# Layer 1 of a two-layer graph kernel: small row steps placed one by one between VectorE's large passes, and ScalarE's bent quarter ahead of a count

## The chip, the cores and the metric

The kernel runs on one core of one Trainium2 chip. The metric is the device time of one execution in microseconds, taken as the median of several runs.

## The reference

The input x has 8192 rows of 128 features, and adj is a dense 8192 x 8192 matrix of 0 and 1 with the diagonal set. Layer 0 takes, for every row, the maximum of x over the row's neighbours. Layer 1 is graph attention with a threshold. All of it is float32. Cut to what is computed:

```python
def _L0_gnn_ref(X, adj):                       # max over the neighbours
    vals = jnp.max(jnp.where(mrows[:, :, None], X[None, :, :], neg), axis=1)
...
def _L1_gnn_ref(input, W, a, adj, M):          # THR = 1e-4, ALPHA = 0.2, NEG = -1e9, M = N = 8192
    h = input @ W
    e = jax.nn.leaky_relu((h[:M] @ a_src)[:, None] + (h @ a_dst)[None, :], negative_slope=ALPHA)
    valid = (adj[:M] > 0) & (h.sum(axis=1) != 0)[None, :]
    att = jax.nn.softmax(jnp.where(valid, e, NEG), axis=1)
    att = jnp.where(valid, att, 0.0)
    L = valid.sum(axis=1).astype(h.dtype)
    top = att.max(axis=1)
    attention = jnp.where(att >= THR, att, 0.0) * L[:, None]
    attention = jnp.where((top > THR)[:, None], attention, 0.0)
    h_prime = attention @ h
    return jax.nn.elu(h[:M] + h_prime)

x = _layernorm(x + _L0_gnn_ref(x, adj), axis=-1)
x = _layernorm(x + _L1_gnn_ref(x, L1_gnn_W, L1_gnn_a, adj, 8192), axis=-1)
```

## The kernel before

Layer 0 fills roughly the first two thirds of the span and is not touched. Layer 1 takes the 8192 rows in 64 tiles (`t`) of 128 rows, and every tile's 8192 columns in four pieces (`k`) of 2048. For each piece VectorE opens the logits (leaky relu, `columns`, first pass), closes them (subtracts the penalty of missing edges and takes the row maximum, second pass), and, once ScalarE has taken the exponential, clears what lies under the threshold (`threshold`); ScalarE counts the edges (`count`), takes the exponentials (`exps`), copies transposed weights out of PSUM (`take_turned`) and makes the relu part of the fourth piece (`bend`); TensorE transposes the weights (`turn`) and multiplies them with the hidden rows (`mix`), in eight runs a tile. A period of VectorE works on three tiles at once: the logits of tiles t and t+1, the threshold of tile t-1 and the finish (elu, residual, norm) of tile t-2. All engines run in program order and meet at counting semaphores; a small row step of VectorE that reads the result of the one before waits on a semaphore for it. `pen` holds two pieces, and the penalty of piece n is loaded once piece n-2 has been counted.

Of the kernel before, what the change touches and what calls it, by code (L numbers as in the profile page):

```python
# [6 lines left out]
ALU = mybir.AluOpType  # L7
ACT = mybir.ActivationFunctionType
AX_X = mybir.AxisListType.X
# [17 lines left out]
THR = 0.0001  # L27
# [4 lines left out]
TINY = 1.0e-30  # L32
# [3 lines left out]
def resnorm_graph_kernel(nc, x, adj, W, a, out):  # L36
    N, F = x.shape
# [21 lines left out]
    with ctx:  # L59
# [175 lines left out]
        waits_carried = sem("waits_carried")  # L235

        THR_STEPS = 8
        FIN_A, FIN_B = 2, 5
        QT = NT // 4
        RUNS = N // WIDE  # L240
        HALF = RUNS // PIECES
# [5 lines left out]
        def carry(eng):  # L247

            eng.sem_inc(waits_carried, 1)
# [16 lines left out]
        def _(sp):  # L266
            for s, credit in ((groups_done, 1), (picks_ready, 1), (pair_kept[0], 1), (pair_kept[1], 1),
                              (solo_kept, 1), (maxima_kept, 1), (x_maxed, 1)):
                sp.sem_inc(s, credit)
            for s, credit in ((turned, 2 * RUNS), (turned_out, 2), (mixed, 2), (counted, 2)):  # L270
                sp.sem_inc(s, credit)

            def load_adj(c, g, t):
# [135 lines left out]
        def _(act):  # L409
# [167 lines left out]
                               ACT.Copy).then_inc(turned_out, 1)  # L577

            def elu(t):
                act.wait_ge(fin_step, (FIN_A + FIN_B) * t + FIN_A)  # L580
                act.activation(t_p[:, :], t_e[:, :], ACT.Exp).then_inc(elu_exp, 1)

            def act_period(t, par, old, cur, new):

                if old:
                    take_turned(t - 1, 0)
                if cur:
                    count(t, par, 3)
                if old:
                    take_turned(t - 1, 1)  # L590
                if cur:
                    exps(t, par, 0)
                if old:
                    take_turned(t - 1, 2)
                if cur:
                    exps(t, par, 1)
                if old:
                    take_turned(t - 1, 3)
                if new:
                    count(t + 1, 1 - par, 0)  # L600
                if cur:
                    exps(t, par, 2)
                if old:
                    take_turned(t - 1, 4)
                if old >= 2:
                    elu(t - 2)
                if old:
                    take_turned(t - 1, 5)
                if new:
                    count(t + 1, 1 - par, 1)  # L610
                if cur:
                    exps(t, par, 3)
                if old:
                    take_turned(t - 1, 6)
                    take_turned(t - 1, 7)
                if new:
                    count(t + 1, 1 - par, 2)
                    bend(t + 1, 1 - par)

            for k in range(3):  # L620
                count(0, 0, k)
# [198 lines left out]
        def _(dve):  # L820
# [221 lines left out]
            dve.tensor_scalar(dlow[:, :], dcol[:, 0:N - PW], ALPHA, None, ALU.mult).then_inc(low_ready, 1)  # L1042
            dve.wait_ge(low_ready, 1)

            def columns(t, par, k):

                n = PIECES * t + k
                piece = slice(k * PW, (k + 1) * PW)
# [1 line left out]
                if k < PIECES - 1:  # L1050
                    dve.wait_ge(turned, RUNS * t + HALF * (k + 1))
                    carry(dve)
                    dve.scalar_tensor_tensor(w, dcol[:, piece], s_all[:, bass.ds(t, 1)], dlow[:, piece],  # L1053
                                             ALU.add, ALU.max).then_inc(leaky_ready, 1)
                else:
                    dve.wait_ge(bent_ready, t + 1)
                    carry(dve)
                    dve.scalar_tensor_tensor(w, dcol[:, piece], ALPHA, w, ALU.mult, ALU.add  # L1058
                                             ).then_inc(leaky_ready, 1)
                dve.wait_ge(leaky_ready, n + 1)  # L1060
                dve.wait_ge(pen_in[k % 2], 32 * t + 16 * (k // 2) + 16)
                carry(dve)
                dve.tensor_tensor_reduce(w, w, pen[:, k % 2, :], 1.0, FLOOR,  # L1063
                                         ALU.subtract, ALU.max, dmax4[:, par, k:k + 1]).then_inc(logit_ready, 1)

            def shift(t, par):

                dve.wait_ge(logit_ready, PIECES * (t + 1))
                dve.tensor_reduce(col[:, par, 0:1], dmax4[:, par, :], AX_X, ALU.max).then_inc(dmax_ready, 1)
                dve.wait_ge(dmax_ready, t + 1)  # L1070
                dve.tensor_scalar(col[:, par, 2:3], col[:, par, 0:1], NO_LOGIT, -1.0, ALU.max, ALU.mult
                                  ).then_inc(shift_ready, 1)

            def row_step(t, n, ins):

                ins.then_inc(thr_step, 1)
                dve.wait_ge(thr_step, THR_STEPS * t + n)

            def totals(t, par):

                dve.wait_ge(exp_done, PIECES * (t + 1))
                row_step(t, 1, dve.tensor_reduce(col[:, par, 3:4], sum4[:, par, :], AX_X, ALU.add))
                row_step(t, 2, dve.tensor_scalar(col[:, par, 4:5], col[:, par, 3:4], TINY, THR, ALU.max, ALU.mult))

            def threshold(par, k):

                w = wts[:, par, k * PW:(k + 1) * PW]
                dve.scalar_tensor_tensor(w, w, col[:, par, 4:5], w, ALU.is_ge, ALU.mult).then_inc(thr_done, 1)  # L1088

            def factor(t, par):  # L1090

                def cl(n):
                    return col[:, par, n:n + 1]

                row_step(t, 3, dve.tensor_scalar(cl(3), cl(3), TINY, None, ALU.max))
                row_step(t, 4, dve.reciprocal(cl(5), cl(3)))
                row_step(t, 5, dve.scalar_tensor_tensor(cl(6), cl(5), THR, cl(5), ALU.is_gt, ALU.mult))
                dve.wait_ge(counted, PIECES * (t + 1) + 2)
                row_step(t, 6, dve.tensor_reduce(cl(7), cnt4[:, par, :], AX_X, ALU.add))

                row_step(t, 7, dve.tensor_scalar(cl(9), cl(7), 0.5, 0.5 * N, ALU.mult, ALU.add))
                row_step(t, 8, dve.tensor_tensor(cl(8), cl(6), cl(9), ALU.mult))
                assert THR_STEPS == 8

            def finish_a(t, par):

                s = (FIN_A + FIN_B) * t
                dve.wait_ge(mixed, RUNS * (t + 1) + 2)
                dve.scalar_tensor_tensor(t_y[:, :], ps[:, 6 + par, 0:OUT], col[:, par, 8:9], hid[:, t, :],
                                         ALU.mult, ALU.add).then_inc(fin_step, 1)  # L1110
                dve.wait_ge(fin_step, s + 1)
                dve.tensor_scalar(t_e[:, :], t_y[:, :], 0.0, None, ALU.min).then_inc(fin_step, 1)

            def finish_b(t):

                done = [FIN_A]
                x1 = nodes[:, bass.ds(t * P, P)]

                def step(ins):
                    done[0] += 1  # L1120
                    ins.then_inc(fin_step, 1)
                    dve.wait_ge(fin_step, (FIN_A + FIN_B) * t + done[0])

                dve.wait_ge(elu_exp, t + 1)
                step(dve.scalar_tensor_tensor(t_q[:, :], t_y[:, :], 0.0, t_p[:, :], ALU.max, ALU.add))
                carry(dve)
                step(dve.scalar_tensor_tensor(t_q[:, :], t_q[:, :], -1.0, x1, ALU.add, ALU.add,
                                              accum_out=mean[:, 0:1]))
                step(dve.tensor_scalar(mean[:, 1:2], mean[:, 0:1], 1.0 / F, None, ALU.mult))
                carry(dve)  # L1130
                step(dve.tensor_scalar(x1, t_q[:, :], mean[:, 1:2], None, ALU.subtract))
                carry(dve)
                step(dve.scalar_tensor_tensor(t_y[:, :], x1, 1.0, x1, ALU.mult, ALU.mult,
                                              accum_out=var_all[:, bass.ds(t, 1)]))
                assert done[0] == FIN_A + FIN_B

            def dve_period(t, par, old, cur, new):

                if old:
                    totals(t - 1, 1 - par)  # L1140
                    threshold(1 - par, 0)
                if cur:
                    columns(t, par, 3)
                    shift(t, par)
                if old:
                    factor(t - 1, 1 - par)
                    threshold(1 - par, 1)
                if new:
                    columns(t + 1, 1 - par, 0)
                if old:  # L1150
                    threshold(1 - par, 2)
                if new:
                    columns(t + 1, 1 - par, 1)
                if old >= 2:
                    finish_a(t - 2, par)
                if old:
                    threshold(1 - par, 3)
                if new:
                    columns(t + 1, 1 - par, 2)
                if old >= 2:  # L1160
                    finish_b(t - 2)

            for k in range(3):
                columns(0, 0, k)
            dve_period(0, 0, 0, True, True)
            dve_period(1, 1, 1, True, True)
            with dve.Fori(1, NT // 2 - 1) as i:
# [2 lines left out]
            dve_period(NT - 2, 0, 2, True, True)  # L1170
            dve_period(NT - 1, 1, 2, True, False)
            dve_period(NT, 0, 2, False, False)
            finish_a(NT - 1, 1)
            finish_b(NT - 1)
            dve.tensor_scalar(std_all[:, :], var_all[:, :], 1.0 / F, EPS, ALU.mult, ALU.add
                              ).then_inc(end_step, 1)
            dve.wait_ge(std_ready, 1)
# [27 lines left out]
```

## Time and profile before

| what | us |
|---|---|
| median of 3 runs | 7085.51 (7084.53 to 7097.02) |
| the profiled execution, its own time | 7090.82 |
| span of the profiled execution | 7089.1 |
| busy in the span: PE / VectorE / ScalarE | 5840.8 / 6175.2 / 4921.4 |
| 4900 to 6950 us (Layer 1), busy PE / VectorE / ScalarE of 2050 | 1456.1 / 1848.2 / 1546.6 |
| the same stretch, idle of VectorE ahead of the fourth piece's opening pass, which waited for ScalarE | 58.5 (59 times) |
| the same stretch, idle of VectorE ahead of the closing passes | 61.2 (236 times) |

Busy time is the union of an engine's instructions; the rest of a stretch is idle time or time between instructions. The granted TensorE clock over the stretch was 0.88 of full speed. In rows of the trace L1053 and L1058 are the opening passes, L1063 the closing pass, L1088 the threshold, L1109 to L1133 the finish, L1082 to L1102 the row steps, and on ScalarE L556 is the bent piece, L562 the count, L569 the exponentials, L576 the copy of transposed weights.

### The profile page before, as it was taken

Reading aid. Unit: us, or ns where it says so; the run is one execution under the profiler, and the core shown is the slowest. Engines: PE = TensorE matmul, PEld = TensorE weight load, DVE = VectorE, ACT = ScalarE, POOL = GpSimd, SP = SyncE. Lnnn points to the kernel's source line nnn. Section 1 sums busy time; section 2 is a strip of 40 time slices with the busy share of each in tenths; the row PEclk is TensorE's granted clock in tenths of the full one; section 3 lists DMA queues with packets and bytes.
Section 4 is the critical chain, followed back from the end, with each engine's and each line's share of the span. In section 5 each row is a group of like instructions: output and inputs, shape, how many; then the busy total and the mean of one; then the engine's idle time right before and its main releaser. Section 6 shows DMA issues by size and latency. Waiting matters only on the chain.

```text
span 7089.1 us, 124937 instructions
## 1 busy us (share of the span) xinstructions
PE 5840.8 (82%) x34583; PEld 3506.3 (49%) x34583; DVE 6175.2 (87%) x7121; ACT 4921.4 (69%) x7980; POOL 5.8 (0%) x34
## 2 busy tenths in 40 slices
PE   4998989989889989999999899964776777777676
PEld 2444434444444444444444344433766667667666
DVE  7988989888889888989999888856899998999987
ACT  6776757766667667767777676634777777777775
POOL 0000000000000000000000000000000000000000
PEclk9999999999999999999999999977888998888998
DMA  3333323333333333333333333312222122221221
GB/s 104 97 96 90 96 76 93 93 87 90 90 88 96 90 88 96 98 91 93 92 97 94 84 93 90 89 39 75 62 62 62 59 62 62 62 62 59 62 62 59
DMA packets 311457, 574.55 MB, mean 81 GB/s; under 512 B 35346, under 2 KB 169190, under 8 KB 310518
## 3 DMA queue, kind: packets, MB, share of 16 engines
q1 hardware_dynamic: 301988, 561.01, 28.4%
q8 instruction: 325, 5.32, 0.3%
q10 hardware_dynamic: 8658, 4.23, 0.3%
q14 instruction: 486, 3.98, 0.2%
HBM read 422.60 MB, written 141.43 MB: 80 GB/s over the span
## 4 chain that ended last, share of the span: by engine, by line
PE 50%; DVE 26%; issue 16%; ACT 5%; DVEq 3%; ACTq 0%; DMA 0%; SPq 0%
PE ps L665 38%; DVE best L894 8%; DVE wts L1053 4%; PE ps L805 3%; DVE wts L1088 3%; DVE best L911 3%; PE ps L657 2%; PE ps L648 2%; DVE wts L1058 2%; PE ps L797 2%; ACT pen L562 2%; ACT wts L556 2%; DVEq L920 1%; DVE wts L1063 1%; DVE best L902 1%
## 5 line engine op out<-in xcount | busy, mean ns | idle before, releaser
L665 PE MATMUL ps<-sel_all,parts 128*128 128x512 bf16 x15600 | 3786.9, 382 | 203.0 <-DVE best L894 178.4
L894 DVE TENSOR_TENSOR best<-best,ps 128x1024 f32<-128x1024 f32 x2048 | 2481.2, 1216 | 174.0 <-PE ps L665 128.6
L665 PEld LDWEIGHTS ps<-sel_all,parts 128*128 128x128 bf16 x15600 | 1464.8, 99 | 1890.9 <-DVE best L894 337.8
L437 ACT ACTIVATE code<-ps 128x512 bf16<-128x512 f32 x1050 | 623.8, 594 | 1243.3 <-PE ps L657 1114.0
L797 PE MATMUL ps<-identf,wts 128*128 128x128 f32 x4096 | 592.9, 296 | 674.3 <-DVE wts L1088 673.1
L805 PE MATMUL ps<-hid,wT 128*128 128x128 f32 x8192 | 1060.7, 288 | 1.8 <-ACT wT L576 1.0
L805 PEld LDWEIGHTS ps<-hid,wT 128*128 128x128 f32 x8192 | 1028.2, 205 | 6.3 <-ACT wT L576 5.9
L797 PEld LDWEIGHTS ps<-identf,wts 128*128 128x128 f32 x4096 | 504.9, 153 | 715.4 <-DVE wts L1088 608.8
L883 DVE TENSOR_SCALAR sel_all<-code,cap_k 128x2560 bf16<-128x2560 bf16 x833 | 734.3, 882 | 142.3 <-DVE best L911 100.4
L576 ACT ACTIVATE wT<-ps 128x1024 f32<-128x1024 f32 x512 | 520.6, 1018 | 324.2 <-PE ps L805 283.5
L438 ACT ACTIVATE sel_all<-ps,edge 128x512 bf16<-128x512 f32 x1050 | 713.4, 679 | 0.0
L432 ACT ACTIVATE adj_t<-ps 128x512 bf16<-128x512 bf16 x1050 | 614.2, 585 | 120.7 <-PE ps L648 120.0
L902 DVE TENSOR_TENSOR best<-best,ps 128x512 f32<-128x512 f32 x1024 | 697.0, 681 | 0.0
L425 ACT ACTIVATE pen_o<-adj_i,big 128x635 bf16<-128x635 int32 x844 | 693.6, 822 | 0.0
L562 ACT ACTIVATE pen<-wts,half 128x2048 bf16<-128x2048 f32 x256 | 512.0, 2000 | 252.4 <-DVE dmax L1063 252.4
L1063 DVE CUSTOM_DVE_ANT_0 wts<-wts,pen 128x2048 f32<-128x2048 f32 x256 | 587.0, 2293 | 65.9 <-DVE wts L1053 48.7
L420 ACT ACTIVATE adj_b<-adj_i 128x635 bf16<-128x635 int32 x844 | 615.5, 729 | 0.0
L1088 DVE SCALAR_TENSOR_TENSOR wts<-wts,col 128x2048 f32<-128x2048 f32 x256 | 601.1, 2349 | 4.6
L569 ACT ACTIVATE wts<-wts,col 128x2048 f32<-128x2048 f32 x256 | 511.1, 1996 | 0.0
L648 PEld LDWEIGHTS ps<-ident,adj_b 128*128 128x128 bf16 x4200 | 325.2, 99 | 365.7 <-issue 102.8
L648 PE MATMUL ps<-ident,adj_b 128*128 128x128 bf16 x4200 | 414.0, 222 | 103.7 <-issue 69.4
L1053 DVE SCALAR_TENSOR_TENSOR wts<-dcol,s_all,dlow 128x2048 f32<-128x2048 f32 x192 | 450.3, 2345 | 0.2 <-DVE dlow L1042 0.2
(134 smaller groups left out, 2814.6 us busy)
## 6 DMA issues: line engine op xcount, KB each, us to landing
adj_i<-in_adj SPq DMA_DIRECT2D x848, 317.5 KB, 3.3
pen_scratch<-pen_o SPq DMA_DIRECT2D x844, 158.8 KB, 3.3
pen<-pen_scratch SPq DMA_DIRECT2D x256, 512.0 KB, 3.8
m_x<-in_x SPq DMA_DIRECT2D x16, 256.0 KB, 2.7
dcol<-d_scratch SPq DMA_DIRECT2D x1, 4096.0 KB, 12.2
out_x<-x_all SPq DMA_DIRECT2D x4, 1024.0 KB, 7.5
x_all<-in_x ACTq DMA_DIRECT2D x13, 280.0 KB, 3.9
counts<-code SPq DMA_DIRECT2D x209, 5.0 KB
```

Source lines behind the costliest of these rows:

```text
L425: act.activation(pen_o[:, t, :], adj_i[:, t, :], ACT.Relu, bias=big[:, 0:1], scale=-BIG).then_inc(pen_made, 1)
L438: act.activation(first[:, three_apart[g], q, :], ps_c[:, :], ACT.Relu, bias=edge[:, 0:1]).then_inc(first_ready, 1)
L648: last = pe.transpose(ps_t[:, h + t * P:h + (t + 1) * P], adj_b[:, two_apart[g], t, q, :], ident[:, :])
L665: last = pe.matmul(dst, parts[:, part, blk, :], picked, start=(part == 0), stop=(part == 2))
L797: last = pe.transpose(ps[:, 2 * ring[j] + i // 4, (i % 4) * P:(i % 4 + 1) * P], wts[:, par, b * P:(b + 1) * P], identf[:, :])
L805: last = pe.matmul(po[par], wT[:, j % 2, i * P:(i + 1) * P], hid[:, b, :], start=(b == 0), stop=(b == NT - 1))
L883: dve.tensor_scalar(sel[:, k - 1, :, :], code[:, three_apart[g], :, :], cap_k[:, k:k + 1], 128.0 - k, ALU.min, ALU.is_equal).then_inc(sel_ ...
L894: dve.tensor_tensor(acc, acc, got, ALU.max).then_inc(pair_kept[p], 1)
L902: dve.tensor_tensor(best[:, 4, :], best[:, 4, :], ps_g[:, 4, :], ALU.max).then_inc(solo_kept, 1)
L1053: dve.scalar_tensor_tensor(w, dcol[:, piece], s_all[:, bass.ds(t, 1)], dlow[:, piece], ALU.add, ALU.max).then_inc(leaky_ready, 1)
L1063: dve.tensor_tensor_reduce(w, w, pen[:, k % 2, :], 1.0, FLOOR, ALU.subtract, ALU.max, dmax4[:, par, k:k + 1]).then_inc(logit_ready, 1)
L1088: dve.scalar_tensor_tensor(w, w, col[:, par, 4:5], w, ALU.is_ge, ALU.mult).then_inc(thr_done, 1)
```

## The change

On VectorE the opening and the closing pass become two functions, so that other work can stand between them. The row steps (eight a tile) and the finish (seven steps a tile) become functions of a step number; each waits, when its turn comes, for the step that it depends on, and no longer right behind the step that it follows. The period places them one by one between the large passes. A credit of 1 on `fin_step` stands for the work ahead of the first tile. On ScalarE the order of a period changes: the second copy of transposed weights goes ahead of the fourth count, the counts of the next tile's pieces 0 and 1 move behind an exponential each, the elu moves ahead, and `bend` of the next tile goes ahead of its third count. The same operations on the same operands run on every engine.

```diff
--- before.py
+++ after.py
@@ -235,7 +235,7 @@
         waits_carried = sem("waits_carried")
 
         THR_STEPS = 8
-        FIN_A, FIN_B = 2, 5
+        FIN = 7
         QT = NT // 4
         RUNS = N // WIDE
         HALF = RUNS // PIECES
@@ -267,7 +267,7 @@
             for s, credit in ((groups_done, 1), (picks_ready, 1), (pair_kept[0], 1), (pair_kept[1], 1),
                               (solo_kept, 1), (maxima_kept, 1), (x_maxed, 1)):
                 sp.sem_inc(s, credit)
-            for s, credit in ((turned, 2 * RUNS), (turned_out, 2), (mixed, 2), (counted, 2)):
+            for s, credit in ((turned, 2 * RUNS), (turned_out, 2), (mixed, 2), (counted, 2), (fin_step, 1)):
                 sp.sem_inc(s, credit)
 
             def load_adj(c, g, t):
@@ -577,18 +577,16 @@
                                ACT.Copy).then_inc(turned_out, 1)
 
             def elu(t):
-                act.wait_ge(fin_step, (FIN_A + FIN_B) * t + FIN_A)
+                act.wait_ge(fin_step, FIN * t + 3)
                 act.activation(t_p[:, :], t_e[:, :], ACT.Exp).then_inc(elu_exp, 1)
 
             def act_period(t, par, old, cur, new):
 
                 if old:
                     take_turned(t - 1, 0)
+                    take_turned(t - 1, 1)
                 if cur:
                     count(t, par, 3)
-                if old:
-                    take_turned(t - 1, 1)
-                if cur:
                     exps(t, par, 0)
                 if old:
                     take_turned(t - 1, 2)
@@ -596,26 +594,27 @@
                     exps(t, par, 1)
                 if old:
                     take_turned(t - 1, 3)
+                if old >= 2:
+                    elu(t - 2)
+                if cur:
+                    exps(t, par, 2)
+                if old:
+                    take_turned(t - 1, 4)
                 if new:
                     count(t + 1, 1 - par, 0)
+                if old:
+                    take_turned(t - 1, 5)
                 if cur:
-                    exps(t, par, 2)
-                if old:
-                    take_turned(t - 1, 4)
-                if old >= 2:
-                    elu(t - 2)
-                if old:
-                    take_turned(t - 1, 5)
+                    exps(t, par, 3)
+                if old:
+                    take_turned(t - 1, 6)
                 if new:
                     count(t + 1, 1 - par, 1)
-                if cur:
-                    exps(t, par, 3)
-                if old:
-                    take_turned(t - 1, 6)
+                if old:
                     take_turned(t - 1, 7)
                 if new:
+                    bend(t + 1, 1 - par)
                     count(t + 1, 1 - par, 2)
-                    bend(t + 1, 1 - par)
 
             for k in range(3):
                 count(0, 0, k)
@@ -1042,7 +1041,7 @@
             dve.tensor_scalar(dlow[:, :], dcol[:, 0:N - PW], ALPHA, None, ALU.mult).then_inc(low_ready, 1)
             dve.wait_ge(low_ready, 1)
 
-            def columns(t, par, k):
+            def open_columns(t, par, k):
 
                 n = PIECES * t + k
                 piece = slice(k * PW, (k + 1) * PW)
@@ -1057,111 +1056,157 @@
                     carry(dve)
                     dve.scalar_tensor_tensor(w, dcol[:, piece], ALPHA, w, ALU.mult, ALU.add
                                              ).then_inc(leaky_ready, 1)
+
+            def close_columns(t, par, k):
+
+                n = PIECES * t + k
+                w = wts[:, par, k * PW:(k + 1) * PW]
                 dve.wait_ge(leaky_ready, n + 1)
                 dve.wait_ge(pen_in[k % 2], 32 * t + 16 * (k // 2) + 16)
                 carry(dve)
                 dve.tensor_tensor_reduce(w, w, pen[:, k % 2, :], 1.0, FLOOR,
                                          ALU.subtract, ALU.max, dmax4[:, par, k:k + 1]).then_inc(logit_ready, 1)
 
-            def shift(t, par):
+            def row_max(t, par):
 
                 dve.wait_ge(logit_ready, PIECES * (t + 1))
                 dve.tensor_reduce(col[:, par, 0:1], dmax4[:, par, :], AX_X, ALU.max).then_inc(dmax_ready, 1)
+
+            def shift(t, par):
+
                 dve.wait_ge(dmax_ready, t + 1)
                 dve.tensor_scalar(col[:, par, 2:3], col[:, par, 0:1], NO_LOGIT, -1.0, ALU.max, ALU.mult
                                   ).then_inc(shift_ready, 1)
 
-            def row_step(t, n, ins):
-
-                ins.then_inc(thr_step, 1)
-                dve.wait_ge(thr_step, THR_STEPS * t + n)
-
-            def totals(t, par):
-
-                dve.wait_ge(exp_done, PIECES * (t + 1))
-                row_step(t, 1, dve.tensor_reduce(col[:, par, 3:4], sum4[:, par, :], AX_X, ALU.add))
-                row_step(t, 2, dve.tensor_scalar(col[:, par, 4:5], col[:, par, 3:4], TINY, THR, ALU.max, ALU.mult))
-
-            def threshold(par, k):
+            def row_step(t, n, par):
+
+                def cl(i):
+                    return col[:, par, i:i + 1]
+
+                if n == 1:
+                    dve.wait_ge(exp_done, PIECES * (t + 1))
+                    dve.tensor_reduce(cl(3), sum4[:, par, :], AX_X, ALU.add).then_inc(thr_step, 1)
+                elif n == 2:
+                    dve.wait_ge(thr_step, THR_STEPS * t + 1)
+                    dve.tensor_scalar(cl(4), cl(3), TINY, THR, ALU.max, ALU.mult).then_inc(thr_step, 1)
+                elif n == 3:
+                    dve.wait_ge(thr_step, THR_STEPS * t + 2)
+                    dve.tensor_scalar(cl(3), cl(3), TINY, None, ALU.max).then_inc(thr_step, 1)
+                elif n == 4:
+                    dve.wait_ge(counted, PIECES * (t + 1) + 2)
+                    dve.tensor_reduce(cl(7), cnt4[:, par, :], AX_X, ALU.add).then_inc(thr_step, 1)
+                elif n == 5:
+                    dve.wait_ge(thr_step, THR_STEPS * t + 3)
+                    dve.reciprocal(cl(5), cl(3)).then_inc(thr_step, 1)
+                elif n == 6:
+                    dve.wait_ge(thr_step, THR_STEPS * t + 4)
+                    dve.tensor_scalar(cl(9), cl(7), 0.5, 0.5 * N, ALU.mult, ALU.add).then_inc(thr_step, 1)
+                elif n == 7:
+                    dve.wait_ge(thr_step, THR_STEPS * t + 5)
+                    dve.scalar_tensor_tensor(cl(6), cl(5), THR, cl(5), ALU.is_gt, ALU.mult).then_inc(thr_step, 1)
+                else:
+                    dve.wait_ge(thr_step, THR_STEPS * t + 7)
+                    dve.tensor_tensor(cl(8), cl(6), cl(9), ALU.mult).then_inc(thr_step, 1)
+
+            def threshold(t, par, k):
 
                 w = wts[:, par, k * PW:(k + 1) * PW]
+                if k == 0:
+                    dve.wait_ge(thr_step, THR_STEPS * t + 2)
                 dve.scalar_tensor_tensor(w, w, col[:, par, 4:5], w, ALU.is_ge, ALU.mult).then_inc(thr_done, 1)
 
-            def factor(t, par):
-
-                def cl(n):
-                    return col[:, par, n:n + 1]
-
-                row_step(t, 3, dve.tensor_scalar(cl(3), cl(3), TINY, None, ALU.max))
-                row_step(t, 4, dve.reciprocal(cl(5), cl(3)))
-                row_step(t, 5, dve.scalar_tensor_tensor(cl(6), cl(5), THR, cl(5), ALU.is_gt, ALU.mult))
-                dve.wait_ge(counted, PIECES * (t + 1) + 2)
-                row_step(t, 6, dve.tensor_reduce(cl(7), cnt4[:, par, :], AX_X, ALU.add))
-
-                row_step(t, 7, dve.tensor_scalar(cl(9), cl(7), 0.5, 0.5 * N, ALU.mult, ALU.add))
-                row_step(t, 8, dve.tensor_tensor(cl(8), cl(6), cl(9), ALU.mult))
-                assert THR_STEPS == 8
-
-            def finish_a(t, par):
-
-                s = (FIN_A + FIN_B) * t
-                dve.wait_ge(mixed, RUNS * (t + 1) + 2)
-                dve.scalar_tensor_tensor(t_y[:, :], ps[:, 6 + par, 0:OUT], col[:, par, 8:9], hid[:, t, :],
-                                         ALU.mult, ALU.add).then_inc(fin_step, 1)
-                dve.wait_ge(fin_step, s + 1)
-                dve.tensor_scalar(t_e[:, :], t_y[:, :], 0.0, None, ALU.min).then_inc(fin_step, 1)
-
-            def finish_b(t):
-
-                done = [FIN_A]
+            def finish(t, n, par):
+
                 x1 = nodes[:, bass.ds(t * P, P)]
-
-                def step(ins):
-                    done[0] += 1
-                    ins.then_inc(fin_step, 1)
-                    dve.wait_ge(fin_step, (FIN_A + FIN_B) * t + done[0])
-
-                dve.wait_ge(elu_exp, t + 1)
-                step(dve.scalar_tensor_tensor(t_q[:, :], t_y[:, :], 0.0, t_p[:, :], ALU.max, ALU.add))
-                carry(dve)
-                step(dve.scalar_tensor_tensor(t_q[:, :], t_q[:, :], -1.0, x1, ALU.add, ALU.add,
-                                              accum_out=mean[:, 0:1]))
-                step(dve.tensor_scalar(mean[:, 1:2], mean[:, 0:1], 1.0 / F, None, ALU.mult))
-                carry(dve)
-                step(dve.tensor_scalar(x1, t_q[:, :], mean[:, 1:2], None, ALU.subtract))
-                carry(dve)
-                step(dve.scalar_tensor_tensor(t_y[:, :], x1, 1.0, x1, ALU.mult, ALU.mult,
-                                              accum_out=var_all[:, bass.ds(t, 1)]))
-                assert done[0] == FIN_A + FIN_B
+                if n == 1:
+                    dve.wait_ge(mixed, RUNS * (t + 1) + 2)
+                    dve.wait_ge(thr_step, THR_STEPS * (t + 1))
+                    dve.wait_ge(fin_step, FIN * t + 1)
+                    carry(dve)
+                    dve.scalar_tensor_tensor(t_y[:, :], ps[:, 6 + par, 0:OUT], col[:, par, 8:9], hid[:, t, :],
+                                             ALU.mult, ALU.add).then_inc(fin_step, 1)
+                elif n == 2:
+                    dve.wait_ge(fin_step, FIN * t + 2)
+                    dve.tensor_scalar(t_e[:, :], t_y[:, :], 0.0, None, ALU.min).then_inc(fin_step, 1)
+                elif n == 3:
+                    dve.wait_ge(elu_exp, t + 1)
+                    dve.scalar_tensor_tensor(t_q[:, :], t_y[:, :], 0.0, t_p[:, :], ALU.max, ALU.add
+                                             ).then_inc(fin_step, 1)
+                elif n == 4:
+                    dve.wait_ge(fin_step, FIN * t + 4)
+                    carry(dve)
+                    dve.scalar_tensor_tensor(t_q[:, :], t_q[:, :], -1.0, x1, ALU.add, ALU.add,
+                                             accum_out=mean[:, 0:1]).then_inc(fin_step, 1)
+                elif n == 5:
+                    dve.wait_ge(fin_step, FIN * t + 5)
+                    dve.tensor_scalar(mean[:, 1:2], mean[:, 0:1], 1.0 / F, None, ALU.mult).then_inc(fin_step, 1)
+                elif n == 6:
+                    dve.wait_ge(fin_step, FIN * t + 6)
+                    carry(dve)
+                    dve.tensor_scalar(x1, t_q[:, :], mean[:, 1:2], None, ALU.subtract).then_inc(fin_step, 1)
+                else:
+                    dve.wait_ge(fin_step, FIN * t + 7)
+                    carry(dve)
+                    dve.scalar_tensor_tensor(t_y[:, :], x1, 1.0, x1, ALU.mult, ALU.mult,
+                                             accum_out=var_all[:, bass.ds(t, 1)]).then_inc(fin_step, 1)
 
             def dve_period(t, par, old, cur, new):
 
-                if old:
-                    totals(t - 1, 1 - par)
-                    threshold(1 - par, 0)
+                prev, out_of = 1 - par, old >= 2
+                if old:
+                    row_step(t - 1, 1, prev)
+                    row_step(t - 1, 2, prev)
+                    threshold(t - 1, prev, 0)
                 if cur:
-                    columns(t, par, 3)
+                    open_columns(t, par, 3)
+                if old:
+                    for n in range(3, 7):
+                        row_step(t - 1, n, prev)
+                if cur:
+                    close_columns(t, par, 3)
+                if old:
+                    row_step(t - 1, 7, prev)
+                if cur:
+                    row_max(t, par)
+                if old:
+                    row_step(t - 1, 8, prev)
+                if cur:
                     shift(t, par)
                 if old:
-                    factor(t - 1, 1 - par)
-                    threshold(1 - par, 1)
+                    threshold(t - 1, prev, 1)
+                if out_of:
+                    finish(t - 2, 1, par)
                 if new:
-                    columns(t + 1, 1 - par, 0)
-                if old:
-                    threshold(1 - par, 2)
+                    open_columns(t + 1, prev, 0)
+                if out_of:
+                    finish(t - 2, 2, par)
+                if old:
+                    threshold(t - 1, prev, 2)
                 if new:
-                    columns(t + 1, 1 - par, 1)
-                if old >= 2:
-                    finish_a(t - 2, par)
-                if old:
-                    threshold(1 - par, 3)
+                    close_columns(t + 1, prev, 0)
+                    open_columns(t + 1, prev, 1)
+                if out_of:
+                    finish(t - 2, 3, par)
+                if old:
+                    threshold(t - 1, prev, 3)
+                if out_of:
+                    finish(t - 2, 4, par)
                 if new:
-                    columns(t + 1, 1 - par, 2)
-                if old >= 2:
-                    finish_b(t - 2)
+                    close_columns(t + 1, prev, 1)
+                if out_of:
+                    finish(t - 2, 5, par)
+                if new:
+                    open_columns(t + 1, prev, 2)
+                if out_of:
+                    finish(t - 2, 6, par)
+                if new:
+                    close_columns(t + 1, prev, 2)
+                if out_of:
+                    finish(t - 2, 7, par)
 
             for k in range(3):
-                columns(0, 0, k)
+                open_columns(0, 0, k)
+                close_columns(0, 0, k)
             dve_period(0, 0, 0, True, True)
             dve_period(1, 1, 1, True, True)
             with dve.Fori(1, NT // 2 - 1) as i:
@@ -1170,8 +1215,9 @@
             dve_period(NT - 2, 0, 2, True, True)
             dve_period(NT - 1, 1, 2, True, False)
             dve_period(NT, 0, 2, False, False)
-            finish_a(NT - 1, 1)
-            finish_b(NT - 1)
+            for n in range(1, FIN + 1):
+                finish(NT - 1, n, 1)
+            dve.wait_ge(fin_step, FIN * NT + 1)
             dve.tensor_scalar(std_all[:, :], var_all[:, :], 1.0 / F, EPS, ALU.mult, ALU.add
                               ).then_inc(end_step, 1)
             dve.wait_ge(std_ready, 1)
```

## Rows read from the trace of the kernel before

**Rows 1.** Timeline of VectorE, 5500 to 5600 us: start, duration, engine, line, operation, tiles.

```profile
5513.31 2.35 DVE L1088 SCALAR_TENSOR_TENSOR wts<-wts,col 128x2048 f32<-128x2048 f32 x1
...
5544.88 0.28 DVE L1125 SCALAR_TENSOR_TENSOR t_q<-t_y,t_p 128x128 f32<-128x128 f32 x1
...
5547.75 2.35 DVE L1088 SCALAR_TENSOR_TENSOR wts<-wts,col 128x2048 f32<-128x2048 f32 x1
5550.80 2.29 DVE L1058 SCALAR_TENSOR_TENSOR wts<-dcol,wts 128x2048 f32<-128x2048 f32 x1 [0.70 <-ACT wts L556]
...
5557.20 2.35 DVE L1088 SCALAR_TENSOR_TENSOR wts<-wts,col 128x2048 f32<-128x2048 f32 x1
...
5581.37 2.35 DVE L1088 SCALAR_TENSOR_TENSOR wts<-wts,col 128x2048 f32<-128x2048 f32 x1
```

**Rows 2.** Timeline of ScalarE, the same stretch: the next tile's first count.

```profile
5567.91 1.99 ACT L562 ACTIVATE pen<-wts,half 128x2048 bf16<-128x2048 f32 x1
```

**Rows 3.** The page's DMA issues: count, KB each, median us to landing.

```profile
pen<-pen_scratch SPq DMA_DIRECT2D x256, 512.0 KB, 3.8
```

More of the change, by code:

```diff
@@ L598, in act_period @@
                     take_turned(t - 1, 3)
-                if new:
-                    count(t + 1, 1 - par, 0)
+                if old >= 2:
+                    elu(t - 2)
                 if cur:
@@ L604, in act_period @@
                     take_turned(t - 1, 4)
-                if old >= 2:
-                    elu(t - 2)
+                if new:
+                    count(t + 1, 1 - par, 0)
                 if old:
                     take_turned(t - 1, 5)
-                if new:
-                    count(t + 1, 1 - par, 1)
                 if cur:
@@ L614, in act_period @@
                     take_turned(t - 1, 6)
+                if new:
+                    count(t + 1, 1 - par, 1)
+                if old:
                     take_turned(t - 1, 7)
                 if new:
+                    bend(t + 1, 1 - par)
                     count(t + 1, 1 - par, 2)
-                    bend(t + 1, 1 - par)
             for k in range(3):
@@ L1163, in _ @@
+                if new:
+                    open_columns(t + 1, prev, 2)
+                if out_of:
+                    finish(t - 2, 6, par)
+                if new:
+                    close_columns(t + 1, prev, 2)
+                if out_of:
+                    finish(t - 2, 7, par)
             for k in range(3):
-                columns(0, 0, k)
+                open_columns(0, 0, k)
+                close_columns(0, 0, k)
             dve_period(0, 0, 0, True, True)
```

## The prediction

> VectorE sets the pace of Layer 1. Its threshold pass of piece 0 comes back after 34.4 and 33.6 us, about 34.0 us a tile [rows 1], of which the twelve large passes fill some 27.5. The change takes nothing from those passes; it takes the seams between them.
>
> The terms, per tile. The fourth opening waits 0.7 to 1.2 us for ScalarE's bent piece [rows 1]; with the bend ahead of a 2 us count that wait goes: 0.9. From that opening to the threshold of piece 1 it took 6.4 us [rows 1]; with the row steps in the shadow of the two passes I estimate 5.1: 1.3. From the finish's third step to the next threshold it took 2.4 to 2.9 us [rows 1]; spread out, the same steps should cost about 1.4: 1.2. Two openings and closings that are no longer neighbours lose their wait of 0.3 each: 0.6. Together 4.0, a period of 30.0 us.
>
> Something is given back. The first count of the next tile, which started 10.7 us behind the threshold of piece 1 [rows 1, 2], now stands behind elu, an exponential and a copy, so it ends about 15.8 us behind it. Only then is the penalty of piece 2 loaded, 3.8 us [rows 3], and lands near 19.8, while VectorE would want it at 19.3. ScalarE's chain through the bend is nearly as tight. I give back 0.5: a period of 30.5, and 3.5 us times 64 tiles is 224 us. The rest of the program stays. That makes 6860 us.
>
> The strongest way to a slower time: the later count and penalty, or an elu that comes late, hold VectorE for over 4 us in each tile, which ends near 7110 us.
>
> I predict 6860 us, with a range of 6810 to 6940. The chances are 0.95 for faster, 0.02 for within 0.2% and 0.03 for slower.

## The result, and the profile after

| | median us | ratio to before, 95% interval |
|---|---|---|
| before | 7091.27 (7084.53 to 7098.12) | |
| after | 6890.11 (6883.86 to 6897.15) | 0.9712 (0.9701 to 0.9724) |

The change saves 201.2 us, 3.14 us for each of the 64 tiles of Layer 1. All of it comes from Layer 1: its first opening pass starts at 4860.87 us in the trace of before and at 4861.94 us in the trace of after, and from there to the end of the span it is 2228.2 against 2024.3 us.

The page of the kernel after, its first line and the busy times, then the transfer of the penalty:

```profile
span 6886.2 us, 124404 instructions
PE 5784.8 (84%) x34108; PEld 3478.1 (51%) x34583; DVE 6091.8 (88%) x7121; ACT 4918.2 (71%) x7980; POOL 5.8 (0%) x34
...
pen<-pen_scratch SPq DMA_DIRECT2D x256, 512.0 KB, 3.8
```

VectorE runs as many instructions as before (7121), and its large passes last as long as before. What shrank is what lies between them. The timeline of VectorE after, one period (start us, us, engine, line, operation, tiles; in brackets the idle time before it and what ended it). L1116 is the threshold, L1052 and L1057 are the openings, L1067 is the closing pass, L1126 to L1150 are the finish, L1088 to L1109 the row steps:

```profile
5520.03 2.35 DVE L1116 SCALAR_TENSOR_TENSOR wts<-wts,col 128x2048 f32<-128x2048 f32 x1
5522.30 2.28 DVE L1057 SCALAR_TENSOR_TENSOR wts<-dcol,wts 128x2048 f32<-128x2048 f32 x1
5524.50 0.14 DVE L1094 TENSOR_SCALAR col<-col 128x1 f32<-128x1 f32 x1
5524.57 0.14 DVE L1097 TENSOR_REDUCE col<-cnt 128x1 f32<-128x4 f32 x1
5524.68 0.16 DVE L1100 RECIPROCAL col<-col 128x1 f32<-128x1 f32 x1
5524.78 0.15 DVE L1103 TENSOR_SCALAR col<-col 128x1 f32<-128x1 f32 x1
5525.07 2.29 DVE L1067 CUSTOM_DVE_ANT_0 wts<-wts,pen 128x2048 f32<-128x2048 f32 x1
...
5527.67 2.34 DVE L1116 SCALAR_TENSOR_TENSOR wts<-wts,col 128x2048 f32<-128x2048 f32 x1
...
5539.32 0.29 DVE L1133 SCALAR_TENSOR_TENSOR t_q<-t_y,t_p 128x128 f32<-128x128 f32 x1
5539.52 2.35 DVE L1116 SCALAR_TENSOR_TENSOR wts<-wts,col 128x2048 f32<-128x2048 f32 x1
...
5544.27 2.35 DVE L1052 SCALAR_TENSOR_TENSOR wts<-dcol,s_all,dlow 128x2048 f32<-128x2048 f32 x1
5546.53 0.28 DVE L1146 TENSOR_SCALAR x_all<-t_q,mean 128x128 f32 x1
5548.11 2.29 DVE L1067 CUSTOM_DVE_ANT_0 wts<-wts,pen 128x2048 f32<-128x2048 f32 x1 [1.30 <-DMA pen<-pen_scratch]
...
5550.92 2.35 DVE L1116 SCALAR_TENSOR_TENSOR wts<-wts,col 128x2048 f32<-128x2048 f32 x1
```

These rows answer to [rows 1]. The period, threshold of piece 0 to threshold of piece 0, is 5550.92 - 5520.03 = 30.9 us here, and 30.7 us as the mean of the 58 whole periods from 4950 to 6750 us, where it was 34.0. The fourth opening (L1057) starts 2.27 us behind the threshold, with no wait for the bent piece. From it to the threshold of piece 1 it takes 5527.67 - 5522.30 = 5.4 us, where it was 6.25 to 6.4: four row steps run while the opening's result is still awaited. One new wait is there: the last closing pass stands for 1.30 us until the penalty of piece 2 has landed. This is one of the longer ones; the mean over the stretch is 1.11 us (66.7 us, 60 times, below).

The timeline of ScalarE after, the count that releases this penalty; the row answers to [rows 2]:

```profile
5541.57 2.00 ACT L562 ACTIVATE pen<-wts,half 128x2048 bf16<-128x2048 f32 x1
5543.47 0.20 ACT L562 ACTIVATION_READ_ACCUMULATOR pen<-wts,half 128x1 f32 x1
```

The count starts 13.9 us behind the threshold of piece 1 (10.7 us before) and ends 16.0 us behind it; the closing pass starts another 4.4 us later. The issue-to-landing median of the transfer is 3.8 us as before [rows 3].

The view of waits, Layer 1 from 4950 to 6800 us, after (engine, line, waited for: us in total, times, longest us):

```profile
PE ps L796 <- DVE wts L1116: 385.3, 120, 5.7
ACT wT L576 <- PE ps L804: 191.0, 61, 3.7
ACT pen L562 <- DVE dmax L1067: 104.6, 60, 1.8
DVE wts L1067 <- DMA pen<-pen_scratch: 66.7, 60, 1.7
DVE wts L1067 <- issue: 6.0, 29, 0.2
```

VectorE's one wait of size is that for the penalty, once a tile. On the page it is 74.6 us for the whole run, 1.17 us for each of the 64 tiles.

### The profile page after: what moved, and what is told of

It reads as the page before. It is cut to its first block, busy times and chain, and to the rows that moved or that the text cites. A ratio compares the mean times of both kernels' runs of the same rounds, so it can differ in the third digit from the quotient of the medians.

```text
span 6886.2 us, 124404 instructions
## 1 busy us (share of the span) xinstructions
PE 5784.8 (84%) x34108; PEld 3478.1 (51%) x34583; DVE 6091.8 (88%) x7121; ACT 4918.2 (71%) x7980; POOL 5.8 (0%) x34
## 4 chain that ended last, share of the span: by engine, by line
PE 60%; DVE 20%; issue 11%; ACT 5%; DVEq 3%; DMA 0%; ACTq 0%; SPq 0%; another core or an unknown queue 0%
PE ps L664 39%; PE ps L804 9%; DVE best L893 8%; PE ps L796 6%; DVE best L910 3%; PE ps L647 3%; PE ps L656 3%; DVE wts L1116 2%; DVE wts L1057 2%; ACT wts L556 2%; ACT wT L576 2%; DVEq L919 1%; ACT pen L562 1%; DVE best L901 1%; DVE sel_all L882 0%
## 5 line engine op out<-in xcount | busy, mean ns | idle before, releaser
L664 PE MATMUL ps<-sel_all,parts 128*128 128x512 bf16 x15136 | 3707.4, 383 | 220.4 <-DVE best L893 180.9
L804 PE MATMUL ps<-hid,wT 128*128 128x128 f32 x8192 | 1045.6, 285 | 43.4 <-ACT wT L576 43.4
L804 PEld LDWEIGHTS ps<-hid,wT 128*128 128x128 f32 x8192 | 1007.7, 201 | 55.2 <-ACT wT L576 55.2
L1067 DVE CUSTOM_DVE_ANT_0 wts<-wts,pen 128x2048 f32<-128x2048 f32 x256 | 586.3, 2290 | 86.5 <-DMA pen<-pen_scratch 74.6
L1116 DVE SCALAR_TENSOR_TENSOR wts<-wts,col 128x2048 f32<-128x2048 f32 x256 | 600.9, 2347 | 2.3
L1052 DVE SCALAR_TENSOR_TENSOR wts<-dcol,s_all,dlow 128x2048 f32<-128x2048 f32 x192 | 450.5, 2346 | 0.2 <-DVE dlow L1041 0.2
```

Of the source, the lines that this page charges most:

```text
L664: last = pe.matmul(dst, parts[:, part, blk, :], picked, start=(part == 0), stop=(part == 2))
L804: last = pe.matmul(po[par], wT[:, j % 2, i * P:(i + 1) * P], hid[:, b, :], start=(b == 0), stop=(b == NT - 1))
```

## Experiments

My theory was that the gain is VectorE's seams, that ScalarE's new order is needed to let VectorE have it, and that a part is given back through the late penalty. The rivals were that ScalarE's new order is the cause, and that the wait for the penalty is one for the transfer itself.

### VectorE's new order alone

ScalarE's period is that of before, except that its elu waits for the new number of finish steps.

```diff
                 if old:
                     take_turned(t - 1, 0)
+                if cur:
+                    count(t, par, 3)
+                if old:
                     take_turned(t - 1, 1)
                 if cur:
-                    count(t, par, 3)
                     exps(t, par, 0)
...
+                if new:
+                    count(t + 1, 1 - par, 0)
+                if cur:
+                    exps(t, par, 2)
+                if old:
+                    take_turned(t - 1, 4)
                 if old >= 2:
                     elu(t - 2)
-                if cur:
-                    exps(t, par, 2)
-                if old:
-                    take_turned(t - 1, 4)
...
                 if new:
+                    count(t + 1, 1 - par, 2)
                     bend(t + 1, 1 - par)
-                    count(t + 1, 1 - par, 2)
```

The count of the next tile's piece 1 goes back ahead of the fourth exponential as well.

> VectorE's new order with ScalarE's old order. My theory (the gain is VectorE's small steps leaving the seams, and ScalarE's order must fit it): the finish's third step now comes 11.7 us behind the threshold of piece 1, but in ScalarE's old order elu stands behind an exponential, a count and a copy and ends some 15.8 us behind it, so VectorE waits about 4 us for it, and about 1.5 to 2 us more for the bent piece: a period of 34 to 36 us, 7080 to 7220 us in all. If the two halves simply add and VectorE's interleaving is most of the gain: a period near 31.7 us, 6940 us. If ScalarE's order is what gained: near 7090 us, without a wait for elu.

Measured: 7306.73 us, ratio 1.0315 (1.0298 to 1.0332). The waits of VectorE in this kernel, 4950 to 6750 us:

```profile
DVE t_q L1134 <- ACT t_p L581: 240.3, 48, 5.1
DVE wts L1058 <- ACT wts L556: 126.0, 48, 3.1
```

The third finish step waits 5.0 us a tile for elu and the fourth opening 2.6 us for the bent piece. I had expected 4 and up to 2, so the time lies 87 us above my range; the waits are the ones that I had named. One part of the miss can be read: elu ends 16.7 us behind the threshold of piece 1 (mean of 47 periods), where I had taken 15.8 from a single period of the kernel before, whose mean is 16.4. The new order of VectorE alone makes the kernel 3% slower.

### VectorE's new order, and elu moved ahead

As above, but elu stands right behind the fourth copy of transposed weights. The diff is against the kernel above.

```diff
                 if old:
                     take_turned(t - 1, 3)
+                if old >= 2:
+                    elu(t - 2)
                 if new:
                     count(t + 1, 1 - par, 0)
...
-                if old >= 2:
-                    elu(t - 2)
```

> VectorE's new order, ScalarE's old order except that elu stands right behind the fourth copy. No wait for elu; the penalty of piece 2 comes early again, so the wait for it (1.17 us a tile in the changed kernel) goes; the bent piece ends about 26.3 us behind the threshold of piece 1 while the fourth opening is wanted at 24.5, so about 1.8 us of waiting for it comes back. My theory: a period of 31.5 to 32 us, 6925 to 6965 us. If the rest of ScalarE's reorder were the larger part of the gain: above 7000 us.

Measured: 6990.93 us, ratio 0.9866 (0.985 to 0.9883). The waits of VectorE, the same stretch:

```profile
DVE wts L1058 <- ACT wts L556: 139.3, 55, 2.8
DVE wts L1068 <- issue: 5.6, 27, 0.2
...
DVE t_q L1134 <- ACT t_p L581: 0.8, 4, 0.2
```

Moving this one short activation (0.31 us) is worth 316 us against the run without it. The wait for the penalty is gone, that for the bent piece is 2.5 us a tile where I had expected 1.8; the time is 26 us above my range. So VectorE's order with elu in its place brings 96 us, and the rest of ScalarE's reorder another 101. By the waits that is the bend: it takes 2.5 us a tile away, and the later count gives 1.1 back.

### The small steps together again

Only VectorE's order is changed back: every opening beside its closing, row steps 3 to 8 in a row, finish steps 3 to 7 in a row; finish steps 1 and 2 stay early.

```diff
                 if cur:
                     open_columns(t, par, 3)
-                if old:
-                    for n in range(3, 7):
-                        row_step(t - 1, n, prev)
-                if cur:
                     close_columns(t, par, 3)
-                if old:
-                    row_step(t - 1, 7, prev)
-                if cur:
                     row_max(t, par)
-                if old:
-                    row_step(t - 1, 8, prev)
-                if cur:
                     shift(t, par)
                 if old:
+                    for n in (3, 5, 7, 4, 6, 8):
+                        row_step(t - 1, n, prev)
+                    dve.wait_ge(thr_step, THR_STEPS * t)
                     threshold(t - 1, prev, 1)
...
                 if new:
                     open_columns(t + 1, prev, 2)
-                if out_of:
-                    finish(t - 2, 6, par)
-                if new:
                     close_columns(t + 1, prev, 2)
                 if out_of:
-                    finish(t - 2, 7, par)
+                    for n in range(3, FIN + 1):
+                        finish(t - 2, n, par)
+                    dve.wait_ge(fin_step, FIN * (t - 1) + 1)
```

> The changed kernel with VectorE's small steps put together again: row steps 3 to 8 in a row behind the shift, finish steps 3 to 7 in a row behind the last closing pass, each waiting right behind the one before, and every opening beside its closing; finish step 1 and 2 stay early and ScalarE's new order stays. My theory: the seams come back, 3.1 us a tile, and only the wait for the bent piece stays away; the penalty of piece 2 lands about as VectorE wants it: a period of 33.2 to 33.8 us, 7040 to 7075 us. If ScalarE's new order were the cause: within 20 us of 6890 us.

Measured: 7091.02 us, ratio 1.0007 (0.9998 to 1.0017): nothing is left of the gain. The groups of VectorE, 4950 to 6750 us (line, engine, operation, tiles, count, busy us, mean ns, then idle us before and its releasers):

```profile
L1067 DVE CUSTOM_DVE_ANT_0 wts<-wts,pen 128x2048 f32<-128x2048 f32 x212 | 486.0, 2292 | 107.5 <-DMA pen<-pen_scratch 67.8 <-DVE wts L1052 26.6 <-DVE wts L1057 13.2
...
L1057 DVE SCALAR_TENSOR_TENSOR wts<-dcol,wts 128x2048 f32<-128x2048 f32 x53 | 121.0, 2284 | 0.0
```

ScalarE's order alone removes the wait for the bent piece (0.0 us, 0.99 us a tile before) and brings one of 1.28 us a tile for the penalty (67.8 us in 53 tiles), so the two cancel. I had expected the penalty to land about as VectorE wants it, and so 16 to 51 us less time. The rival, ScalarE's order as the cause, is out.

### The finish steps together

Of VectorE's order only finish steps 3 to 7 go back to one place.

```diff
-                if out_of:
-                    finish(t - 2, 3, par)
                 if old:
                     threshold(t - 1, prev, 3)
-                if out_of:
-                    finish(t - 2, 4, par)
...
                 if out_of:
-                    finish(t - 2, 7, par)
+                    for n in range(3, FIN + 1):
+                        finish(t - 2, n, par)
```

> The changed kernel with finish steps 3 to 7 alone put in a row behind the last closing pass; row steps, the two early finish steps and ScalarE's order stay. With all steps together the kernel took 201 us more. If the gain is spread over the seams as the two traces read (finish 1.8 to 2.0 us a tile from the last closing pass to the next threshold, row steps 0.9 to 1.0, the rest pairs of passes): 115 to 130 us more than the changed kernel, 7005 to 7020 us. If the row steps behind the fourth piece were the larger part: under 6960 us.

Measured: 7032.44 us, ratio 0.9912 (0.9895 to 0.9928): 142 us more than the changed kernel, 2.2 us a tile, and 12 us above my range. The timeline of VectorE where the finish now stands:

```profile
5524.61 2.29 DVE L1067 CUSTOM_DVE_ANT_0 wts<-wts,pen 128x2048 f32<-128x2048 f32 x1 [1.88 <-DMA pen<-pen_scratch]
...
5527.34 0.29 DVE L1138 SCALAR_TENSOR_TENSOR t_q<-t_q,x_all 128x128 f32<-128x128 f32 x1 [0.23 <-DVE t_q L1133]
...
5528.49 0.29 DVE L1150 SCALAR_TENSOR_TENSOR t_y<-x_all 128x128 f32 x1 [0.23 <-DVE x_all L1146]
...
5529.40 2.35 DVE L1116 SCALAR_TENSOR_TENSOR wts<-wts,col 128x2048 f32<-128x2048 f32 x1
```

From the last closing pass to the next threshold it is 4.8 us, where the changed kernel has 2.8. And the wait for the penalty grows to 128.3 us in 55 tiles, 2.3 us each: without the small steps in front of it VectorE arrives earlier at a transfer that does not. The 12 us above my range come from there as well: the last closing pass starts 20.8 us behind the threshold of piece 1, where the changed kernel has 20.2 (means), since ScalarE's first copy behind TensorE's pause comes at 7.4 and not at 6.9 us and takes the count and its transfer along. So the place of the finish is the larger part of the 201 us: about 117 us (1.8 us a tile) by the longer way from the last closing pass to the threshold, the rest by the later penalty. The third opening and closing are neighbours again here too. 59 us are left for the row steps and the other pairs.

### The first count earlier

The changed kernel with the next tile's first count ahead of the third exponential.

```diff
                 if old >= 2:
                     elu(t - 2)
+                if new:
+                    count(t + 1, 1 - par, 0)
                 if cur:
                     exps(t, par, 2)
                 if old:
                     take_turned(t - 1, 4)
-                if new:
-                    count(t + 1, 1 - par, 0)
```

> The changed kernel with the next tile's first count put back ahead of the third exponential, nothing else. My theory: the penalty of piece 2 is loaded about 2.9 us sooner and lands before VectorE wants it, so its wait of 1.17 us a tile goes to under 0.1; the chain over the copies and the bent piece then sets the period at 29.8 to 30.1: 6820 to 6845 us. If the wait were for the transfer itself or for its queue, and not for the count that releases it: it stays near 1.2 us and the time near 6890 us.

Measured: 6882.48 us, ratio 0.9713 (0.9697 to 0.9729), 8 us less than the changed kernel and no clear difference. The waits of VectorE, 4950 to 6750 us:

```profile
DVE wts L1057 <- ACT wts L556: 50.8, 59, 0.9
DVE wts L1067 <- issue: 6.0, 29, 0.2
```

The wait for the penalty is gone, so it was one for the count and not for the transfer. The gain isn't there, because a wait of 0.86 us a tile for the bent piece took its place. The period is 30.7 us, where I had estimated 29.8 to 30.1 for that chain. ScalarE works without a gap from the first copy behind TensorE's pause to the end of the bend, 17.6 us in both kernels, but this copy comes 7.6 us behind the threshold of piece 1, and 6.9 us in the changed kernel (means of 58 periods each; 7.0 in the period shown). The windows view shows what TensorE did meanwhile (stretch, length, busy us and count of TensorE, weight loads, VectorE, ScalarE, GpSimd, then the granted clock, DMA share, GB/s); first this kernel, the pause, the transposes and the product, then the same three in the changed kernel:

```profile
5509.90:5515.88 5.98, 0.01 (x2) 0.01 (x1) 5.84 (x13) 4.52 (x6) 0.00 (x0) 0.83 0.29 88
5515.88:5517.60 1.72, 1.72 (x8) 1.72 (x9) 1.72 (x2) 1.42 (x2) 0.00 (x0) 0.50 0.49 143
5517.60:5520.90 3.30, 3.30 (x19) 3.30 (x18) 3.30 (x4) 0.00 (x0) 0.00 (x0) 0.54 0.23 84
```

```profile
5524.50:5530.07 5.57, 0.00 (x1) 0.01 (x1) 5.43 (x13) 3.82 (x5) 0.00 (x0) 0.71 0.32 94
5530.07:5531.80 1.73, 1.73 (x8) 1.73 (x9) 1.73 (x2) 1.42 (x2) 0.00 (x0) 0.50 0.58 130
5531.80:5534.50 2.70, 2.70 (x19) 2.70 (x18) 2.70 (x3) 0.00 (x0) 0.00 (x0) 0.66 0.29 111
```

Behind the pause TensorE was granted its lower level, 1.2 GHz (0.50), and the product that ScalarE waits for ran at 0.54 here and at 0.66 there: 3.30 against 2.70 us. With the copy 0.6 us sooner, as in the changed kernel, the same chain would give a period of about 30.1 us (my estimate, 30.7 less 0.6), the upper end of what I had expected. So what kept the gain away is the bent piece together with 0.6 us more of TensorE at 1.2 GHz.

### The bent piece earlier too

The kernel of the last run, and besides the bend ahead of the last copy of transposed weights. The diff is against that kernel.

```diff
-                    take_turned(t - 1, 7)
+                    if not new:
+                        take_turned(t - 1, 7)
                 if new:
                     bend(t + 1, 1 - par)
+                if old and new:
+                    take_turned(t - 1, 7)
+                if new:
                     count(t + 1, 1 - par, 2)
```

> The kernel with the first count earlier, and besides it the bent piece ahead of the last copy of transposed weights. In the run with the count alone the wait for the penalty (66.7 us in the stretch) was gone and a wait for the bent piece (50.8 us) stood in its place. If that wait is the limit, the 0.9 us copy taken out from in front of it frees it: no wait for penalty or bent piece above 0.1 us a tile, a period of 29.8 to 30.0 and 6820 to 6850 us. If TensorE's slow start (1.2 GHz) or the delayed last product holds the tile instead: the wait moves to another place and the time stays at 6870 to 6885 us.

Measured: 6822.3 us, ratio 0.9617 (0.9601 to 0.9633). The groups of VectorE, the same stretch:

```profile
L1071 DVE CUSTOM_DVE_ANT_0 wts<-wts,pen 128x2048 f32<-128x2048 f32 x243 | 556.0, 2288 | 14.9 <-issue 6.0
...
L1061 DVE SCALAR_TENSOR_TENSOR wts<-dcol,wts 128x2048 f32<-128x2048 f32 x61 | 139.4, 2285 | 0.0
```

Both waits are gone and the period is 29.7 us (threshold of piece 0 at 5522.45 and 5552.19 us), which is VectorE's own work. This is what the changed kernel had given back. Two limits stood there, the penalty at 30.7 us and ScalarE's chain through the bend, at about 30.1 us with TensorE's product as in the changed kernel and at 30.7 us with the slower one; taking the first away showed the second.

## Why the prediction was right

**The outcome.** I had forecast 6860 us, within 6810 to 6940, and faster with a chance of 0.95. Measured were 6890.11 us. The direction and the mechanism held; the gain was 201 us where I had 224.

**The main cause.** The change saves time because VectorE, which sets the pace of Layer 1, no longer stops at the seams between its large passes. With only its small steps put in rows again and every opening beside its closing, and ScalarE's new order kept, the kernel took 7091.0 us against 7087.0 for the kernel before: the whole 201 us was gone. With finish steps 3 to 7 alone in a row it took 7032.4 us, 142 us more than the changed kernel. No VectorE work was removed; both kernels run 7121 instructions on it. Rows of the kernel before (start, us, engine, line, operation), row steps and then a pair of passes:

```profile
5555.97 0.14 DVE L1095 TENSOR_SCALAR col<-col 128x1 f32<-128x1 f32 x1
5556.15 0.16 DVE L1096 RECIPROCAL col<-col 128x1 f32<-128x1 f32 x1
5556.35 0.16 DVE L1097 SCALAR_TENSOR_TENSOR col<-col 128x1 f32<-128x1 f32 x1
...
5566.58 2.35 DVE L1053 SCALAR_TENSOR_TENSOR wts<-dcol,s_all,dlow 128x2048 f32<-128x2048 f32 x1
5569.14 2.29 DVE L1063 CUSTOM_DVE_ANT_0 wts<-wts,pen 128x2048 f32<-128x2048 f32 x1 [0.21 <-DVE wts L1053]
```

A row step that waits for the step just before it starts 0.17 to 0.20 us behind that one's start, and one that waits for something older 0.06 to 0.12 us. A closing pass that waits for the opening just before it starts 2.50 to 2.63 us behind it; a pass behind one that it doesn't wait for starts 2.21 to 2.28 us behind. The change fills these gaps with steps whose inputs are old.

**ScalarE's half is no gain by itself but a condition.** I had said that the bend ahead of a count frees 0.9 us a tile: the wait was 58.5 us in 59 tiles before (4900 to 6900 us) and none after. But the same reorder brings the wait for the penalty, and with ScalarE's new order and VectorE's steps together the two cancelled. With VectorE's new order and ScalarE's old one the kernel took 7306.7 us, 3% more than before: VectorE waited 5.0 us a tile for elu and 2.6 us for the bent piece. That is the slower way I had named, an elu that holds VectorE for over 4 us; it is real, and the new place of elu is what keeps it away. With elu alone moved ahead the time was 6990.9 us. So neither half gains alone, 4 us and 220 us the wrong way, and both together gain 201; that the larger part is VectorE's is read from the terms below, 3.3 of 4.3 us.

**The terms of the sum, us a tile.** Measured are means of the 52 whole periods before and the 58 after from 4950 to 6750 us; the terms of passes and finish steps are worked out from single rows.

| term | predicted | measured |
|---|---|---|
| wait of the fourth opening for the bent piece | 0.9 | 1.0 |
| fourth opening to the threshold of piece 1 | 1.3 | 0.9 (6.3 to 5.4) |
| finish steps from the third, and totals | 1.2 | 1.6 (2.6 to 1.1) |
| openings and closings apart | 0.6 | 0.7 |
| two early finish steps | none | 0.1 |
| given back to the penalty of piece 2 | -0.5 | -1.0 |
| together | 3.5 | 3.3 (34.03 to 30.73) |

Over the whole layer it is 3.14 us a tile, so the first and last tiles gain less.

**The step that was mis-sized is the give-back.** I had the penalty of piece 2 land 19.8 us behind the threshold of piece 1 and VectorE want it at 19.3. The closing pass started at 20.2, and VectorE was free for it at 19.15 (means). Most of the error is that I took the 3.8 us from issue to landing for the whole way: from the end of the count to the start of the closing pass it is 4.2 to 4.6 us. My sum was also not clean: 15.8 and 3.8 are 19.6, and I had written 19.8 without a term for the rest. The count ended at 15.9, as forecast, but that was partly luck. I had worked it out from a period of the kernel before in which the first count ended at 12.8, while its mean there is 13.3; the changed kernel happened to have TensorE's product, and so ScalarE's first copy, 0.45 us sooner. The give-back cost about 0.5 us a tile more than forecast, 33 us in 64 tiles, where the gain fell short by 23 us; the other terms, together 0.3 us a tile larger than forecast, made up for some. (The time itself is off by 30 us, since the kernel before measured 6 us more beside the changed one than in its first runs.)

**Nearly as tight, I had said of ScalarE's chain through the bend.** With the next tile's first count moved ahead of the third exponential the wait for the penalty vanished, yet the kernel took 6882.5 us, because VectorE now waited 0.86 us a tile for the bent piece. 0.6 us of that chain was TensorE's first product behind its pause, which ran longer at 1.2 GHz than in the changed kernel; without it the chain would allow a period of about 30.1 us by my estimate, against 30.7. So the chain lay within 0.6 us of the penalty, and it was TensorE's clock that closed the distance, which I had not foreseen. With the bend also moved ahead of the last copy of transposed weights the kernel took 6822.3 us, with neither wait left.

## What to carry to other kernels

On an engine that sets the pace, list each small instruction with the one that makes its input, and place it so that another one, best a large pass, lies between; here its price fell from about 0.2 us to about 0.1 us for a one-column step, and each closing pass taken away from its opening started about 0.3 us sooner. Then move the other engines' work to where it is now wanted: here the same VectorE order was 3% slower or 3% faster, by the order on ScalarE. A wait that appears afterwards is often one of several limits that lie close together, so take the slack of the next chain from the trace before counting the whole wait as gain, read it over many periods and not from one, and take a transfer's way from the event that releases it to the instruction that uses it, not from issue to landing.

## What the hardware showed

- The cost of waiting for one's neighbour inside VectorE. With other work between, the same passes and steps run closer: 2.21 to 2.28 us instead of 2.50 to 2.63 us start to start for a pass of 2048 columns, 0.06 to 0.12 us instead of 0.17 to 0.20 us for a step of one column. No run keeps a dependence and takes its semaphore away, so what each of them costs is not told apart. The Trainium skill, "VectorE: DVE Perf Modes", section "The DRAIN you can't avoid", reports that a semaphore behind each of a chain of eight copies cost nothing extra; no run here repeats that chain. Its "Rules for kernel authors" advise to "Minimize op *count*, not sems". This case's runs differ from that advice: with the count of operations unchanged, putting the steps back beside those that they wait for cost 201 us.
- TensorE pauses 5.6 us a tile in the kernel after (7.1 to 7.8 us before) until piece 1 has passed its threshold, and behind the pause it is granted 1.2 GHz for the transposes and part of the first product. How large that part is differs: the product took 2.7 us after a pause of 5.6 us, 3.3 us after one of 6.0 us, and 2.7 us after one of 7.4 us. So the length of the pause doesn't tell it. What differs is when the clock fell and rose again. Worked out from the mean granted clock of the stretches, it fell 2.3 us into the pause of 5.6 us and rose 0.9 us before the product's end; with the first count earlier it fell 3.9 us into the pause of 6.0 us and rose 0.3 us before the product's end. What decides that moment isn't settled here, and it moved ScalarE's whole chain by 0.6 us a tile. Differences of a few tenths of a us a tile between these kernels contain it.
